# 16 units of the first FFN product in the last attention period, 40 weight sums in the first FFN product

**Trace summary.** How to read it: one execution, slowest core, us unless ns; L and a number is a source line. 1 busy time by engine, 2 the same in 40 slices (tenths; PEclk the granted TensorE clock), 3 DMA queues, 4 the chain that set the end, 5 groups by cost and what they waited for, 6 DMA issues and landing times.

```text
span 2264.5 us, 35955 instructions; the slowest of 8 cores (2248.9 to 2264.5 us)
## 1 busy us (share of the span) xinstructions
PE 1907.1 (84%) x11992; PEld 1064.4 (47%) x11992; DVE 1385.8 (61%) x2247; ACT 1069.7 (47%) x1621; POOL 393.0 (17%) x544
## 2 busy tenths in 40 slices
PE   1221679999999999997589999999898979999997
PEld 0211255756567574755344444444354434444443
DVE  5993336655566556554638888878866354746472
ACT  4987246666666665766645545444388300000000
POOL 0100000010110101101012222222122331414140
PEclk9555799999999999998689999999999989999998
DMA  9989776777667766667846655565799786666561
GB/s 314 327 280 313 237 257 206 243 249 242 233 228 256 254 232 233 215 223 248 304 150 205 197 195 214 202 204 203 228 307 321 235 294 205 208 194 220 196 213 37
DMA packets 90020, 527.84 MB, mean 233 GB/s; under 512 B 12528, under 2 KB 12784, under 8 KB 38640
## 3 DMA queue, kind: packets, MB, share of 16 engines
q1 hardware_dynamic: 38448, 264.42, 34.6%
q0 software_dynamic: 46784, 244.35, 31.8%
q10 hardware_dynamic: 4608, 16.78, 2.7%
HBM read 475.17 MB, written 50.33 MB: 232 GB/s over the span
## 4 chain that ended last, share of the span: by engine, by line
PE 62%; DMA 15%; DVE 10%; issue 7%; ACT 4%; SPq 0%; DVEq 0%; POOL 0%; ACTq 0%; POOLq 0%
PE bk L1270 18%; PE bk L1228 14%; PE ac L1098 9%; PE ac L1113 8%; DMA ss<-w 6%; PE ac L1106 4%; PE bk L1246 3%; DMA ws<-wa 3%; PE tp L1146 2%; PE op L1159 2%; PE sp L1133 2%; DMA ws<-w 2%; DMA ql<-h_d 2%; ACT ss L866 1%; DMA ql<-o_d 1%
## 5 line engine op out<-in xcount | busy, mean ns | idle before, releaser
L1270 PE MATMUL bk<-w2q,hqT 128*128 128x512 bf16 x2048 | 451.8, 382 | 21.0 <-DVE w2q L516 14.6
L1228 PE MATMUL bk<-wr,xf 128*128 128x512 bf16 x2048 | 445.8, 380 | 6.2 <-DVE wr L516 5.2
L513 DVE TENSOR_SCALAR wi<-ws,wsc 128x1024 int32<-128x1024 f32 x384 | 312.1, 813 | 192.4 <-PE bk L1270 137.8
L866 ACT ACTIVATE ss<-ss 128x2048 f32<-128x2048 f32 x162 | 309.1, 1908 | 89.9 <-DMA ss<-w 79.4
L1270 PEld LDWEIGHTS bk<-w2q,hqT 128*128 128x128 bf16 x2048 | 201.4, 99 | 271.0 <-issue 36.5
L1228 PEld LDWEIGHTS bk<-wr,xf 128*128 128x128 bf16 x2048 | 199.9, 98 | 248.1 <-issue 10.6
L940 ACT ACTIVATE pr<-sp,nb,qs 128x2048 bf16<-128x2048 f32 (+7 forms) x128 | 167.7, 1310 | 195.1 <-DVE nb L693 191.7
L690 DVE TENSOR_REDUCE mx<-sp 128x1 f32<-128x2048 f32 (+7 forms) x128 | 173.8, 1358 | 129.1 <-PE sp L1134 128.5
L1113 PE MATMUL ac<-wq,xqT 128*128 128x256 bf16 x2048 | 237.7, 277 | 15.1 <-ACT vv L922 15.1
L1098 PE MATMUL ac<-xqT,wq 128*128 128x512 bf16 x1024 | 235.8, 387 | 5.8 <-DVE wq L516 3.3
L1113 PEld LDWEIGHTS ac<-wq,xqT 128*128 128x128 bf16 x2048 | 201.2, 99 | 42.2 <-issue 16.8
(11 more groups left out here) (139 smaller groups left out, 2097.9 us busy)
## 6 DMA issues: line engine op xcount, KB each, us to landing
ss<-w POOLq DMA_DIRECT2D x128, 1024.0 KB, 6.8
ws<-w SPq DMA_DIRECT2D x128, 1024.0 KB, 6.3
ws<-wa SPq DMA_DIRECT2D x78, 1024.0 KB, 9.8
ss<-wa SPq DMA_DIRECT2D x18, 1024.0 KB, 13.8
xs<-x_all POOLq DMA_DIRECT2D x16, 1024.0 KB, 15.5
ss<-wp POOLq DMA_DIRECT2D x16, 1024.0 KB, 6.7
h_d<-hr POOLq DMA_DIRECT2D x128, 128.0 KB, 3.0
ws<-wp SPq DMA_DIRECT2D x16, 1024.0 KB, 7.5
```

The lines of the kernel that those rows point to most:

```text
L513: v.tensor_scalar(near, ws[n % 3][:, lo:hi], wsc[:, 4 + col:5 + col], 1.0, ALU.mult, ALU.min).then_inc(v_tern.sem, v_tern.up())
L866: a.activation(buf[:, :], buf[:, :], AF.Abs, accum_out=cs[:, n:n + 1]).then_inc(a_sum.sem, a_sum.up(n))
L1228: m = te.matmul(bk[u % 6][:, :], xf[t][:, cc * P:(cc + 1) * P], wr[f % 2][:, cc * 512:(cc + 1) * 512], start=(cc == 0), stop=(cc == CC - 1))
L1270: m = te.matmul(bk[t][:, :], hqT[q][t][:, (fc % 16) * P:(fc % 16 + 1) * P], w2q[n % 4][:, e * 512:(e + 1) * 512], start=(fc == 0), stop=(f ...
```

**Starting point.**

| | us |
|---|---|
| time, median of 3 (2260.16 to 2266.23) | 2262.15 |
| the profiled execution's own time | 2266.05 |
| its span (slowest core, core 2) | 2264.5 |
| busy: TensorE / VectorE / ScalarE | 1907.1 / 1385.8 / 1069.7 |
| chain of waits, of the span: TensorE / DMA / VectorE | 62% / 15% / 10% |
| chain: `DMA ss<-w` | 6% |
| 128 loads `ss<-w`, median from issue to landing | 6.8 |
| last attention period | 1049 to 1149 |
| first FFN product | 1149.8 to 1610 |

**Reference program.**

```python
def _weight_quant(w):          # attention form; the FFN's differs in eps only
    s = 1.0 / jnp.clip(jnp.mean(jnp.abs(w)), 1e-05)
    return jnp.clip(jnp.round(w * s), -1.0, 1.0) / s
def _act_quant(x):
    s = 127.0 / jnp.clip(jnp.max(jnp.abs(x), axis=-1, keepdims=True), 1e-05)
    return jnp.clip(jnp.round(x * s), -128.0, 127.0) / s
...
xn = _layernorm(x, axis=-1)
# _L0_attn_ref
q, k, v = (qkv[:, :, 0], qkv[:, :, 1], qkv[:, :, 2])
attn = jnp.einsum('bnhd,bmhd->bhnm', q, k) * SCALE
attn = jax.nn.softmax(jnp.where(causal, attn, NEG), axis=-1)
out = jnp.einsum('bhnm,bmhd->bnhd', attn, v).reshape(B, N, C)
return _bitlinear(out, w_proj)
# _L0_ffn_ref
h = _bitlinear(x, w1, b1)
h = jax.nn.gelu(h, approximate=False)
return _bitlinear(h, w2, b2)
...
x = x + _L0_attn_ref(xn, L0_attn_w_qkv, L0_attn_w_proj) + _L0_ffn_ref(xn, ...)
```

**Patch.** Sixteen of the 128 units now run in slots 2 to 15 of the last attention period, about one in each (`early`), with their evacuations there; the GELUs and squares of 14 of them run there in pairs (`early_gelu`). The weight blocks that they need are rounded earlier, and their tiles have moved. Of the 144 sums, 104 stay in the attention, spread over its first seven periods, and the last 40 stand among units 22 to 111 of the first FFN product (`late_sum`), through one buffer, `sz`. The work on the attention's output moves from blocks 1 to 8 to blocks 3 to 10. The second FFN matrix's scale is finished near the end of the first product, the projection's before the last attention period. Left out below are moved definitions (`gelu`, `square`, `run_ext`), blank lines, tile addresses (`sz` has its own) and the renumbered accumulators of the projection.

```diff
@@ -95,6 +95,26 @@
 def part_of(c):
     b, even = c // 2, c % 2 == 0
     return (b // NT if even else 2 + b // NT), b % NT
+def early(s):
+    return range(16 * (s - 2) // 14, 16 * (s - 1) // 14) if s >= 2 else range(0)
+def early_gelu(s):
+    return range(early(s).start // 2 * 2 - 2, early(s).start // 2 * 2) if (
+        s >= 3 and early(s).start // 2 > early(s - 1).start // 2) else range(0)
+NS1 = 104
+LATE = N1 + NPJ + N2 - NS1
+def late_sum(u):
+    return [m for m in range(LATE) if 22 + 92 * m // LATE == u]
 def build_once(before):
@@ -331,13 +353,13 @@
             for n in range(NA):
                 load_piece(n)
-            for n in range(NA, NA + 3):
+            for n in range(NA, NA + 7):
                 load_piece(n)
             s.wait_ge(p_u.sem, p_u.at((7, 19)))
             s.wait_ge(st_xf.sem(7), st_xf.full(7))
             for t in range(NT):
                 s.dma_start(out=xf[t][:, :], in_=xf_d[t, :, :]).then_inc(ld_xf.sem(t), 16)
-            for n in range(NA + 3, NA + 84):
+            for n in range(NA + 7, NA + 84):
                 load_piece(n)
             s.wait_ge(p_f.sem, p_f.at((19, 7)))
             s.wait_ge(a_hT.sem, a_hT.at((31, 1)))
@@ -371,15 +393,14 @@
                 g.dma_start(out=bass.AP(o_d, gr * 256, [[C, P], [P * C, NT], [1, 256]]),
                             in_=os_[gr % 2][:, :]).then_inc(st_o.sem(gr), 16)
-            for n in range(N1 + NPJ + N2):
+            for n in range(NS1):
                 if n < 2:
                     g.wait_ge(a_sum.sem, a_sum.at(43 + n))
                 else:
                     g.wait_ge(a_sum.sem, a_sum.at(NA + n - 2))
                 g.dma_start(out=ss[n % 2][:, :], in_=piece_src(NA + n)).then_inc(ld_sum2.sem(n), 16)
-                if n >= 34 and (n - 34) % 16 == 0:
-                    store_o((n - 34) // 16)
-            store_o(7)
+                if n >= 28 and n % 14 == 0:
+                    store_o(n // 14 - 2)
             def load_b1(f):
                 if f >= 2:
@@ -389,17 +410,24 @@
             g.wait_ge(p_u.sem, p_u.at((7, 19)))
             load_b1(0)
             load_b1(1)
-            for q in range(2):
-                g.wait_ge(st_o.sem(6 + q), st_o.full(6 + q))
+            store_o(6)
             for u in range(16 * NT):
                 f, t = divmod(u, NT)
                 if t == 1 and 1 <= f < 15:
                     load_b1(f + 1)
-                if t == 0 and 1 <= f <= 8:
-                    q = f - 1
+                if u == early_gelu(15).stop:
+                    store_o(7)
+                    for q in range(2):
+                        g.wait_ge(st_o.sem(6 + q), st_o.full(6 + q))
+                if t == 0 and 3 <= f <= 10:
+                    q = f - 3
                     if q >= 2:
                         g.wait_ge(a_qy.sem, a_qy.at(q - 2))
                     g.dma_start(out=ql[q % 2][:, :], in_=o_d[q * P:(q + 1) * P, :]).then_inc(ld_o.sem(q), 16)
+                for m in late_sum(u + 2):
+                    if m >= 1:
+                        g.wait_ge(a_sum.sem, a_sum.at(NA + NS1 + m - 1))
+                    g.dma_start(out=sz[:, :], in_=piece_src(NA + NS1 + m)).then_inc(ld_sum3.sem(m), 16)
                 g.wait_ge(a_h.sem, a_h.at(u))
                 g.dma_start(out=h_d[t * P:(t + 1) * P, f * 512:(f + 1) * 512],
                             in_=hr[u % 4][:, :]).then_inc(st_h.sem(u), 16)
@@ -494,7 +522,9 @@
                 elif n < NA + N1 + NPJ:
                     col = 1 if n < NA + N1 else 2
                     f = (n - NA) // 4
-                    if h == 0 and f < 2:
+                    if f == 0 and h == 0:
+                        v.wait_ge(p_u.sem, p_u.at((7, LASTUNIT[n - NA])))
+                    elif h == 0 and f < 2:
                         v.wait_ge(p_u.sem, p_u.at((7, 19)))
                     elif h == 0:
                         v.wait_ge(p_f.sem, p_f.at((f - 2, 7)))
@@ -673,6 +703,30 @@
                 v.tensor_copy(pT[sg % 2][:, b * 1024:b * 1024 + nb_], tp[:, 0:nb_]).then_inc(
                     v_pT.sem, v_pT.up((sg, b)))
+            def z_evac(u):
+                f, t = divmod(u, NT)
+                v.wait_ge(p_f.sem, p_f.at((f, t)))
+                v.wait_ge(ld_b1.sem(f), ld_b1.full(f))
+                if u >= 8:
+                    v.wait_ge(a_sq.sem, a_sq.at(u - 8))
+                else:
+                    v.wait_ge(a_sum.sem, a_sum.at(NA + NS1 - 1))
+                v.scalar_tensor_tensor(zz[u % 8][:, :], (ac[u % 2] if u < 16 else bk[(u - 16) % 6])[:, :], dq1[:, t:t + 1], b1s[f % 2][:, :],
+                                       ALU.mult, ALU.add).then_inc(v_z.sem, v_z.up((f, t)))
...
@@ -684,6 +738,9 @@
                         wscale_fin(1, ac[0][:, 0:1], float(C * F), 1.0e-8)
                         v.tensor_scalar(dq1[:, 0:8], amq[:, 2:24:3], wsc[:, 1:2], None,
                                         ALU.mult).then_inc(v_small.sem, v_small.up("dq1"))
+                    if sg == 112:
+                        wscale_sum(2, NA + N1, NA + N1 + NPJ)
+                        wscale_fin(2, ac[0][:, 0:1], float(C * C), 1.0e-5)
                     v.wait_ge(p_s.sem, p_s.at(sg))
                     if sg >= 2:
                         v.wait_ge(a_exp.sem, a_exp.at(sg - 2))
@@ -703,40 +760,21 @@
                     if s % 4 != 3:
                         k = s - s // 4
                         n = 10 + 6 * g + k // 2
-                        if n < NA:
+                        if n < NA + 4:
                             tern_half(n, k % 2)
                     for j in fillers(s):
                         if j < 4 or 6 <= j < 10:
                             k_evac(g + 1, j)
                 elif sg < NSLOT:
-                    tern_half(NA + s // 2, s % 2)
-            wscale_sum(2, NA + N1, NA + N1 + NPJ)
-            wscale_sum(3, NA + N1 + NPJ, 192)
-            wscale_fin(2, ac[0][:, 0:1], float(C * C), 1.0e-5)
-            wscale_fin(3, ac[1][:, 0:1], float(C * F), 1.0e-8)
...
+                    if s < 4:
+                        tern_half(NA + 4 + s, 0)
+                        tern_half(NA + 4 + s, 1)
+                    for u in early(s):
+                        z_evac(u)
+                    if s >= 8:
+                        tern_half(NA + 8 + (s - 8) // 2, s % 2)
+                    for u in early_gelu(s - 1):
+                        run_ext(u)
             def qp_scale(q):
                 v.wait_ge(ld_o.sem(q), ld_o.full(q))
@@ -756,17 +794,21 @@
                 v.tensor_scalar(qq[q % 2][:, :], qy[q % 2][:, :], MAGIC, None,
                                 ALU.subtract).then_inc(v_qp.sem, v_qp.up(q))
-            for u in range(16 * NT):
+            for u in range(early_gelu(13).stop, 14):
+                run_ext(u)
+            for u in range(16, 16 * NT):
                 f, t = divmod(u, NT)
-                if 1 <= f:
-                    tern_half(NA + 4 * (f + 1) + t // 2, t % 2)
-                if 1 <= f <= 8 and t == 1:
-                    qp_scale(f - 1)
-                if 1 <= f <= 8 and t == 5:
-                    qp_quant(f - 1)
+                tern_half(NA + 4 * (f + 1) + t // 2, t % 2)
+                if u == 117:
+                    wscale_sum(3, NA + N1 + NPJ, 192)
+                if u == 120:
+                    wscale_fin(3, bk[6][:, 0:1], float(C * F), 1.0e-8)
+                if 3 <= f <= 10 and t == 1:
+                    qp_scale(f - 3)
+                if 3 <= f <= 10 and t == 5:
+                    qp_quant(f - 3)
                 z_evac(u)
-                if u >= 2:
-                    run_ext(u - 2)
+                run_ext(u - 2)
             run_ext(126)
             run_ext(127)
             v.wait_ge(v_run.sem, v_run.n)
@@ -949,29 +1007,17 @@
                         a.wait_ge(st_o.sem(gr - 2), st_o.full(gr - 2))
                     a.activation(os_[gr % 2][:, i * 256 + hd * P:i * 256 + hd * P + P], op[:, 0:P], AF.Copy,
                                  scale=rinv[:, so % 4:so % 4 + 1]).then_inc(a_o.sem, a_o.up(so))
-                if sg < NSLOT:
-                    for n in range(10 + 134 * sg // 128, 10 + 134 * (sg + 1) // 128):
+                if sg < 112:
+                    for n in range(10 + (NS1 - 10) * sg // 112, 10 + (NS1 - 10) * (sg + 1) // 112):
                         sum_b(n)
                 if g < 7:
                     for j in fillers(s):
                         if 4 <= j < 6 or j >= 10:
                             qv_evac(g + 1, j)
...
+                elif sg < NSLOT:
+                    for u in early_gelu(s):
+                        gelu(u)
+                        square(u)
             def qp_scaled(q):
                 a.wait_ge(v_small.sem, v_small.at(("qp", q)))
@@ -980,15 +1026,17 @@
                 a.activation(qy[q % 2][:, :], ql[q % 2][:, :], AF.Identity, bias=kc[:, 0:1],
                              scale=qst[:, 16 + q:17 + q]).then_inc(a_qy.sem, a_qy.up(q))
-            for u in range(16 * NT):
```

(116 more changed lines are left out.)

**Outcome.** Run time went up by 1.8%.

The changed kernel takes 2308.0 us (median of three runs, 2306.9 to 2311.1) against 2264.2 us (median of four): a ratio of 1.0185, with a 95% interval of 1.0164 to 1.0205. It is slower by 44 us.

The account below looks back on a forecast made before the run. The prediction took the last attention period as bound by the weight sums' loads and the first FFN product by TensorE. From 2262 us it took 25 (product) and 8 (earlier periods), added 5 (output loads): 2234 us, range 2188 to 2278.

Parts of the forecast that it names:

- 16 units moved out of the product are worth 55 us: First FFN product: 16 units at 3.46 us each move into the starved last attention period, worth 55 us.
- the sums pace the product by a turn of about 9.8 us: First FFN product: 40 sums share one buffer, each load waits for the sum before; 39 turns take 382 us.
- the output loads would take "a few" us behind the sums, 5 in the sum: Attention output loads, behind the sums on one queue: they take longer, adding a few us, 5 in the total.
- The 21 us before the first sum and 32 from the start of the last: First FFN product: 21 us before the first sum, about 32 us after the last, besides the 382 us of turns.
- the last period stays near 100 us: Last attention period: stays near 100 us; sums leave, VectorE takes 16 evacuations, ScalarE alternates exponentials and GELUs.
- the seven earlier periods give 8 us: Seven earlier attention periods: fewer sums give perhaps 8 us, as TensorE idles there only some 4 us each.
- The other side that was named, saturated DMA engines with the product at 500 us: First FFN product: weight streams and stores saturate DMA, turn 11.5 us, stage 500, kernel near 2285 us; slower had chance 0.20.
- the product (494.6 for 435): First FFN product: the stage takes 435 us, against 460 before and 405 if the sums were hidden.

**Why the prediction was wrong.**

The prediction gave 2234 us, faster, within 2188 to 2278; the kernel took 2308. The main cause of the slowdown: the 40 weight sums in the first FFN product run through one buffer, and the loads of the attention's output, which VectorE stands waiting for, come behind their loads in GpSimd's program. With a second buffer and those loads issued 12 units earlier, the 112 units left of the product took 407.9 us and not 494.6, and the kernel 2213.6 us, 0.976 of the time before. The change itself is worth having; the way its sums are fed turns it into a loss.

- **That 16 units moved out of the product are worth 55 us there: right.** With all the sums put back into the attention the product took 401.5 us, against 460.4 for its 128 units before. (That kernel took 2264.1 us all the same, no less than before: the sums then lengthen the seven earlier periods of the attention.)
- **That the sums pace the product by a turn of about 9.8 us (load, sum, issue, next load): right for the bare turn.** With the output loads issued earlier the turn was 9.84 us over 39 turns, and 9.61 us in the last nine of the changed kernel, where no output is loaded. Over all 39 turns of the changed kernel it was 10.80: 421 us and not 382.
- **That the output loads would take "a few" us behind the sums, 5 in the sum: this step failed.** They cost 36 us: issued 12 units earlier, they alone brought the product from 494.6 to 458.5 us and the kernel to 2267.3. The prediction thought of a longer landing, and it was longer, 7.9 us in the median against 5.4; eight times 2.5 us are 20. But VectorE's wait for them grew by 71.5 us, from 23.7 to 95.2, and the other 51 go with the later issue, about 2 us ahead of VectorE's need before and 4 us behind it now: GpSimd waits for a sum before it can issue the next sum's load, and only then comes the output load. VectorE then starves ScalarE, and that delays the next sum. One wait feeds the other. A second buffer removes the late issue, not the price: with it alone GpSimd waited for no sum, but these loads took 10.8 us to land and VectorE waited 63.5 us for them; issuing them earlier was worth another 36 us of the product.
- **The 21 us before the first sum and 32 from the start of the last: too short,** 28 and 46 in the changed kernel, and 28 and 47 with the output loads early, so this miss of 21 us is one of its own. The first sum stands behind unit 22, the seventh of the product (24 us of matmuls), with its evacuation and GELU. In the program VectorE takes the running maximum of a unit two units behind its evacuation, so it cannot run far ahead of ScalarE; when the last sum ended, TensorE still had 11 units to do (178 matmuls, 38.4 us).
- **That the last period stays near 100 us: too short by 19.** It took 118.6 us (98.0 before), and 111 to 119 in all the kernels with the 16 units. ScalarE changes its function table there 13 times at 1.28 us (before, not once), VectorE's work rises from 61.5 of 100 to 78.5 of 119 us, and on the chain of waits stands a load of weights of 15.6 us. Which of them sets the length was not tried.
- **That the seven earlier periods give 8 us: right in direction,** they gave 17. The reason agrees with the rows: in these periods ScalarE waited 38 us for the sums' loads before, 12 us after, and 127 us with all sums put back, where the periods took 770.8 us on the slowest core and not 701.2.
- **The other side that was named, saturated DMA engines with the product at 500 us: the length nearly came, by another cause.** (By the prediction's own terms, 40 us more in the product and 8 less before it, that kernel would end near 2294 us, not 2285.) The product took 494.6 us with the DMA engines 0.72 to 0.79 busy; with a second buffer and early loads the same bytes moved at 304 GB/s and 0.92, in 407.9 us.

The terms off by most are the product (494.6 for 435) and the last period (118.6 for 100). Another 7 us behind the product show on the slowest core alone; the other seven took 651 to 656 us there, against 649 to 657 before.

The Trainium skill, in its page Trainium Kernel Development and Optimization, section Best Practices, says to double-buffer so that DMA overlaps compute; the 50 us of the second buffer agree.

**What to carry to other kernels.**

Work that moves into a stage with idle engines is not free if it comes with a chain of its own: price its turn (load, use, issue, next load) against the interval at which the program places it, here 9.6 us against 8. Then look at what else the issuing engine's program holds: a wait there for a buffer delays every load behind it, also one for another engine that everything else waits for. Issue such loads well before their use, as soon as their buffer is free: that covers a late issue and a longer landing alike.

**What the runs showed of the hardware.**

A load of 512 KB landed in 5.4 us (medians of eight) beside one stream of weights, and in 7.9 beside two. With two buffers for the second stream it took 10.8 where GpSimd issued it 1 to 8 us behind a load of that stream, and 7.5 where all but the first two followed such a load by 5 to 12 us. The Trainium skill, in its page DMA: Bandwidth & Descriptors, section Issuing engines are not separate DMA queues, says that DMAs issued from different engines run on the same 16 DMA engines and interleave; the longer landings beside a second stream agree with it.

One and the same product ran with the DMA engines at 206 GB/s (0.60 busy, sums elsewhere) and at 304 GB/s (0.92 busy, sums inside) in 401.5 and 407.9 us: a longer landing (10.8 us for a sum's load, against 6.9 with one buffer) came with only these 6 us where two buffers cover it.

The granted clock, whose levels are 1.2 and 2.4 GHz, was at the upper one in the steady part of the first product before, with TensorE busy for all of 220 us (1.00); in the changed kernel, with 63 us of 308 idle in gaps, the mean grant was 0.91, so partly the lower level. In the last attention period it went the other way, from 0.68 with 49.6 us of 100 busy to 0.88 with 95.9 of 119.
